# Maxima of |h| by VectorE straight from h, three-tap convolutions shared with ScalarE and Pool in twelve steps, and a last tile in two halves

## The edit

VectorE reduces |h| over four blocks of a quarter window at once, straight from h, for all eight quarters, into eight rows of 256, and the fold is one reduction over the eight. ScalarE's pass that wrote |h| is gone. In the 12 steps 9, 11, 13, 17, 19, 21, 25, 27, 29, 33, 35 and 37 of the 512, ScalarE makes the middle and the right tap, Pool adds them, and VectorE adds the left one. In the last tile the last 16 matmuls are ordered by bank, and each bank is evicted and stored by itself.

```diff
+TWO_TAPS = tuple(k for k in range(9, 40) if k % 8 in (1, 3, 5))
+    def sp_last(e):
+        t = NO - 1
+        for i in range(2):
+            e.wait_ge(v_o, 2 * t + 1 + i)
+            e.dma_start(out=out_h[t * 128:(t + 1) * 128, 512 * i:512 * (i + 1)],
+                        in_=ro[:, (t % 2) * D + 512 * i:(t % 2) * D + 512 * (i + 1)]).then_inc(d_o[t % 2], 16)
+    def pool_taps(e, k):
+        n = two_tap_steps(k)
+        A = tapA[:, (k % 4) * WIN:(k % 4 + 1) * WIN]
+        e.wait_ge(a_A, k + 1)
+        e.wait_ge(a_R, n)
+        e.tensor_tensor(A, A, tapR[:, (n % 4) * WIN:(n % 4 + 1) * WIN], Alu.add).then_inc(p_A, 1)
     def pe_f2(e, v):
...
+        if t == NO - 1 and u >= 12:
+            b, c0 = ((b0, 0), (b1, 512))[u // 14]
+            for hc in range(4 * (u % 2) + 24, 4 * (u % 2) + 28):
+                lhs = n2T[:, (s * HC + hc) * 128:(s * HC + hc + 1) * 128]
+                i = e.matmul(b[:, 0:512], lhs, q2[:, hc * D + c0:hc * D + c0 + 512],
+                             start=False, stop=(hc == HC - 1))
+            i.then_inc(t_f2, 1)
+            return
-    def act_abs(e, Q):
...
+    def act_R(e, k):
+        hc, n = k % HC, two_tap_steps(k)
+        if n > 4:
+            e.wait_ge(p_A, n - 4)
+        e.activation(tapR[:, (n % 4) * WIN:(n % 4 + 1) * WIN], f1bank[f1_slot(k)][:, 2:2 + WIN], Act.Copy,
+                     scale=cwc[:, hc * 3 + 2:hc * 3 + 3]).then_inc(a_R, 1)
+    def dve_tap_last(e, k):
+        bank, c, A, Y = tap_bufs(k)
+        e.wait_ge(p_A, two_tap_steps(k))
+        e.scalar_tensor_tensor(Y, bank[:, 0:WIN], cwc[:, c:c + 1], A, Alu.mult, Alu.add).then_inc(v_Y, 1)
     def dve_max(e, Q):
         w, q = Q // 8, Q % 8
-        if q == 0:
-            return
-        e.wait_ge(a_ab, Q + 1)
...
-            e.tensor_max(mx[:], mx[:], b1 if q % 2 else b0).then_inc(v_m, 1)
+        e.wait_ge(a_h, Q + 1)
+        if q == 0 and w:
+            e.wait_ge(v_fo, w)
+        e.reduce_max(mx8[:, q * WIN:(q + 1) * WIN].rearrange("p (c o) -> p c o", o=1),
+                     h2[w % 2][:, q * 1024:(q + 1) * 1024].rearrange("p (h c) -> p c h", h=4),
+                     AX.X, apply_absolute_value=True).then_inc(v_m, 1)
     def dve_fold(e, w):
-        e.wait_ge(v_m, 7 * w + 7)
-        ch(e.tensor_max(mx[:, 0:512], mx[:, 0:512], mx[:, 512:1024]))
-        cw(e)
+        e.wait_ge(v_m, 8 * w + 8)
         if w:
             e.wait_ge(t_mx, w)
-        e.tensor_max(mf[:], mx[:, 0:256], mx[:, 256:512]).then_inc(v_fo, 1)
+        e.reduce_max(mf[:].rearrange("p (c o) -> p c o", o=1), mx8[:].rearrange("p (q c) -> p c q", q=8),
+                     AX.X).then_inc(v_fo, 1)
     def dve_out(e, t):
...
+            if i and t == NO - 1:
+                e.wait_ge(t_f2, 16 * (t + 1))
...
             if k < STEPS and k % 2 == 1:
                 dve_tap_left(e, k - 1)
-                dve_tap_left(e, k)
-                dve_tap_right(e, k - 1)
-                dve_tap_right(e, k)
+                if k in TWO_TAPS:
+                    dve_tap_right(e, k - 1)
+                    dve_tap_last(e, k)
+                else:
+                    dve_tap_left(e, k)
+                    dve_tap_right(e, k - 1)
+                    dve_tap_right(e, k)
```

More of the change, by code:

```diff
@@ L46, with one_tap_steps, two_tap_steps @@
 CLIP_AHEAD = 2
+TWO_TAPS = tuple(k for k in range(9, 40) if k % 8 in (1, 3, 5))
+def one_tap_steps(k):
+    return sum(m not in TWO_TAPS for m in range(k + 1))
+def two_tap_steps(k):
+    return sum(m <= k for m in TWO_TAPS)
 def silu_at(Q):
@@ L201, in build_nc @@
     y4 = sf("y4", [128, 2 * 4 * WIN])
-    ab4 = sf("ab4", [128, 2 * 4 * WIN])
-    mx = sf("mx", [128, 4 * WIN])
+    tapR = sf("tapR", [128, 4 * WIN])
+    mx8 = sf("mx8", [128, 8 * WIN])
     mf = sf("mf", [128, WIN])
@@ L269, in build_nc @@
     a_h = sem("a_silu")
-    a_ab = sem("a_abs_h")
+    a_R = sem("a_tap_right")
+    p_A = sem("p_taps_added")
     a_s2 = sem("a_s2b")
@@ L434, in sp @@
                 sp_win(e, t // 2 + 2)
-            sp_out(e, t)
+            if t == NO - 1:
+                sp_last(e)
+            else:
+                sp_out(e, t)
             if t + 2 < NO:
@@ L438, in sp @@
         e.wait_ge(d_o[0], 16 * 16)
-        e.wait_ge(d_o[1], 16 * 16)
+        e.wait_ge(d_o[1], 16 * 17)
     def pool_rstd(e, p):
@@ L530, in pool @@
         e.wait_ge(v_r, 64)
+        for k in TWO_TAPS:
+            pool_taps(e, k)
         e.wait_ge(d_r[0], 16 * 16)
@@ L935, in act @@
                 act_A(e, k)
+            if k in TWO_TAPS:
+                act_R(e, k)
             Q = k // 4 - 1
@@ L939, in act @@
                     act_silu(e, Q)
-                if k == silu_at(Q) + 1:
-                    act_abs(e, Q)
             if 0 <= w < NW and j == C_S2:
@@ L1100, in dve_tap_right @@
         bank, c, A, Y = tap_bufs(k)
-        e.wait_ge(v_B, k + 1)
+        e.wait_ge(v_B, one_tap_steps(k))
         if k >= 8 and k % 4 == 0:
@@ L1158, in dve_out @@
         w = t // 2
-        e.wait_ge(t_f2, 16 * (t + 1))
+        e.wait_ge(t_f2, 16 * (t + 1) - 2 * (t == NO - 1))
         e.wait_ge(d_xa[t % 2], 16 * (t // 2 + 1))
```

## The program it belongs to

```python
xn = _layernorm(x)
x = x + attn(xn)  + ffn(xn)          # attn: GLU, 15-tap grouped convolution, W2

def bit_linear(x, w):                # act_quant: 127 / max|x| of each token, rounded
    return einsum('bsd,hd->bsh', act_quant(x), weight_quant(w))   # weights -1, 0, 1

def ffn(x):                          # 1024 -> 4096 -> 1024
    h = bit_linear(x, w1)
    h = depthwise_conv1d(h, conv_w, conv_b)     # 3 taps along the tokens
    h = silu(h)
    return bit_linear(h, w2)         # needs max|h| over the 4096 channels of a token
```

## Baseline

| | before |
|---|---|
| time, median of 2 | 1400.98 us (1400.37 to 1401.60) |
| profiled execution: its own time | 1401.57 us |
| its span (slowest core; 1390.1 to 1400.0 over the cores) | 1400.0 us |
| TensorE busy | 1322.9 us (94%) |
| VectorE busy | 1037.9 us (74%) |
| ScalarE busy | 773.1 us (55%) |
| Pool busy | 573.2 us (41%) |
| granted TensorE clock, mean of a core | 0.989 to 0.995 |

### One profiled run, no edit

One profiled execution on the slowest core, in us unless ns is written; L12 is line 12 of the kernel. 1 busy time (PEld: TensorE's weight loads), 2 busy tenths in 40 slices (PEclk: granted clock), 3 DMA queues, 4 the chain that ended last, 5 costly groups with the idle time before them and its releaser, 6 DMA issues.

```text
span 1400.0 us, 29074 instructions; the slowest of 8 cores (1390.1 to 1400.0 us)
## 1 busy us (share of the span) xinstructions
PE 1322.9 (94%) x9183; PEld 803.3 (57%) x9183; DVE 1037.9 (74%) x1929; ACT 773.1 (55%) x1151; POOL 573.2 (41%) x609
## 2 busy tenths in 40 slices
PE   3799998999999979999999999999999999999998
PEld 1344444444444656666666666666666666666653
DVE  6566565776673587888888788888888888878874
ACT  2357666356556676555555555555555555555540
POOL 5353232576764104324333253343342443334335
PEclk9999999999999999999999999999999999999999
DMA  9989999338957201232133122321332223213223
GB/s 284 315 239 309 316 299 311 128 106 290 281 192 244 103 17 18 74 77 62 46 93 77 47 62 66 87 62 46 77 79 59 62 53 101 63 46 68 72 59 90
DMA packets 86133, 177.86 MB, mean 127 GB/s; under 512 B 40888, under 2 KB 41032, under 8 KB 85984
## 3 DMA queue, kind: packets, MB, share of 16 engines
q1 hardware_dynamic: 63376, 96.88, 21.5%
q10 hardware_dynamic: 17792, 61.77, 14.4%
q0 software_dynamic: 4816, 17.37, 7.9%
HBM read 124.28 MB, written 42.81 MB: 119 GB/s over the span
## 4 chain that ended last, share of the span: by engine, by line
PE 71%; DMA 8%; issue 6%; POOL 6%; DVE 5%; ACT 2%; ACTq 0%; POOLq 0%; DVEq 0%; SPq 0%
PE bk L658 31%; PE bk L676 15%; PE bk L678 8%; PE bT L678 7%; DMA q<-fw2t 4%; DMA q<-fw1t 3%; PE bk L581 2%; PE bk L583 2%; PE bk L641 2%; PE bk L642 2%; POOL stg L481 1%; POOL q L481 1%; POOL lnc L451 1%; DMA q<-W 1%; PE bC L623 1%
## 5 line engine op out<-in xcount | busy, mean ns | idle before, releaser
L658 PE MATMUL bk<-nTw,q 128*128 128x258 bf16 x4096 | 494.8, 273 | 10.9 <-DVE y L1104 10.3
L840 ACT ACTIVATE tapA<-bk,cb_c,cw_c 128x256 f32<-128x256 f32 x512 | 287.5, 562 | 361.6 <-PE bk L658 347.0
L658 PEld LDWEIGHTS bk<-nTw,q 128*128 128x128 fp8e4 x4096 | 398.0, 98 | 111.3 <-issue 18.9
L676 PE MATMUL bk<-q,n2T 128*128 128x512 fp8e4 x1024 | 388.1, 379 | 1.7 <-DVE n2T L1154 1.6
L1097 DVE SCALAR_TENSOR_TENSOR tapA<-bk,cw_c,tapA 128x256 f32<-128x256 f32 x512 | 241.2, 479 | 148.4 <-ACT tapA L840 146.6
L542 POOL TENSOR_TENSOR qt<-h2a,s2b 128x1024 f32<-128x1024 f32 x64 | 157.2, 2462 | 331.4 <-DVE n2T L1154 179.9
L542 POOL TENSOR_TENSOR qt<-h2b,s2b 128x1024 f32<-128x1024 f32 x64 | 158.3, 2484 | 254.6 <-DVE n2T L1154 160.2
L1104 DVE SCALAR_TENSOR_TENSOR y<-bk,cw_c,tapA 128x256 f32<-128x256 f32 x512 | 222.0, 474 | 0.3
L581 PE MATMUL bk<-W1s,xnT 128*128 128x512 bf16 x512 | 199.0, 389 | 7.8 <-DVE W1s L994 5.4
L583 PE MATMUL bk<-W1s,xnT 128*128 128x512 bf16 x512 | 198.5, 388 | 0.0
L678 PE MATMUL bk<-q,n2T 128*128 128x512 fp8e4 x512 | 194.0, 379 | 0.0
(11 more groups left out here) (108 smaller groups left out, 1389.3 us busy)
## 6 DMA issues: line engine op xcount, KB each, us to landing
stg<-fw2t ACTq DMA_DIRECT2D x40, 512.0 KB, 8.1
xr<-xin SPq DMA_DIRECT2D x33, 512.0 KB, 11.4
scr_r<-rt SPq DMA_DIRECT2D x32, 512.0 KB, 4.2
ro<-scr_r SPq DMA_DIRECT2D x32, 512.0 KB, 3.6
ro<-xin POOLq DMA_DIRECT2D x32, 512.0 KB, 5.9
out<-ro SPq DMA_DIRECT2D x32, 512.0 KB, 2.7
q<-fw1t ACTq DMA_DIRECT2D x31, 512.0 KB, 12.5
q<-fw2t ACTq DMA_DIRECT2D x24, 512.0 KB, 15.6
```

Of the source, the lines that this page charges most:

```text
L658: i = e.matmul(bank[:, 0:258], q1[:, kc * HID + hc * 128:kc * HID + (hc + 1) * 128], nTw[:, o:o + 258], start=(kc == 0), stop=(kc == KC - 1))
L676: e.matmul(b0[:, 0:512], lhs, q2[:, hc * D:hc * D + 512], start=(hc == 0), stop=(hc == HC - 1))
L840: e.activation(tapA[:, (k % 4) * WIN:(k % 4 + 1) * WIN], bank[:, 1:1 + WIN], Act.Identity, bias=cbc[:, hc:hc + 1], scale=cwc[:, hc * 3 + 1 ...
```

## Timing with the edit

The edit cost 3.4% of the run time.

The changed kernel takes 1449.84 us (median) against 1401.94 us before, both from runs made side by side: a ratio of 1.0343, 95% interval [1.0332, 1.0355]. It is 3.4% slower, some 48 us, well outside the forecast range. Times are medians of all executions, while each ratio with its interval leaves out those that a lower clock of a die made clearly longer, so it is not always the quotient of two medians.

What follows compares the result with a forecast made beforehand. TensorE was taken to bound the kernel nearly everywhere after attention. In the ramp, 2 us less VectorE work and 2 us less waiting for the middle tap, plus 1 us at the end: 5 us off 1401, so 1396 us, range 1391 to 1401.

Steps and rivals of the forecast that it cites:

- the strided one runs like the contiguous one: Ramp, VectorE: each of two more maxima reductions takes about 1.2 us, if strided access costs the same as contiguous (1.22 us).
- the long stage: From 540 to 1390 us: TensorE busy 846.36 of 850 us, VectorE 687.08; the other maxima change little.
- a slow strided reduction: At half the contiguous rate, 128 reductions add 150 us, using up VectorE's 163 free us: about 1420 us; slower given 0.03.
- The ramp, FFN1 without FFN2: TensorE waits for VectorE's taps there; VectorE does some 2 us less, and waits 2 us less for the middle tap.
- the hop over Pool: In the ramp's two-tap steps: it lengthens the chain of one step, but four banks cover it.
- The end: After the last matmuls: one eviction (0.7 us) and part of the last store go under the matmuls, 1 us.

## Afterwards

### Why the prediction was wrong

The main cause is the new fold and the new maximum of a window's first quarter, both reductions over blocks 1 KB apart, which stand on VectorE in the longest stretch of each window that it runs through without a pause. Each window is 2.9 us longer, 44 us over 15 windows, of 48 us in all; with the old maxima and the old fold put back the kernel took 1403.29 us, ratio 1.00. Cut to two of its eight rows, the fold alone gives 2.3 us a window back (1413.59 us in place of 1449.84); cut to a copy, the first quarter's maximum alone gives 0.9 (1435.70 us). Together that is a little over the 2.9; no run cut both, so that the two draw on the same pause of VectorE, soon after the first quarter's maximum, is argued, not shown.

**The step that failed first: "the strided one runs like the contiguous one".** The prediction priced the new maxima at 1.2 us, from a reduction of a contiguous row of 1,024 elements (1.22 us), and the fold of 2,048 at an estimated 2.2. They took 1.92 and 3.66 us, (3.66 - 1.92) us / 1024 = 1.7 ns for each further element. With neighbours reduced in place of blocks 1 KB apart, as many elements and results took 1.21 and 2.28 us, 1.04 ns for each further element, and the kernel 1405.90 us. The row of a reduction was a fair price for the operation, but not for its access pattern, and no row that the prediction used had that pattern. The Trainium skill, "SBUF — State Buffer", section "Door 1: The DMA port swizzle", has SBUF in lines of 16 bytes, with full bandwidth for consecutive accesses to one line and a penalty for each access that crosses to another; these durations agree in direction, 1.92 us against 1.21 for four floats 1 KB apart or side by side.

**The step behind it: where slack was counted.** The prediction took the long stage, after the first 46 steps, as one with nothing to give or lose, since VectorE was busy 687 of 850 us there, and its sum has no term for the fold and the first quarter's maximum in the windows of that stage. The free time is not where the work was added. In most groups of four steps in mid-window VectorE waits some 1.2 us for the middle tap, and the longer maxima vanish there: with the four middle maxima of each window cut to copies, VectorE did 70 us less from 600 to 1340 us (588.89 busy in place of 658.77), and TensorE's waits and the windows' length stayed the same. Where one window ends and the next begins, VectorE runs for 23 us without a pause of more than 0.2, and TensorE waits there for two things. Its transposes wait for the fold's result itself (13.9 us from 600 to 1340), and FFN1 waits for taps that free its banks and that queue behind the fold and behind the first quarter's maximum (17.2 us); the kernel before had neither wait. Neither step alone makes the loss: with neighbours reduced, at the prices that the prediction had, a window took 56.5 us in place of 56.2; and the 51 us by which VectorE was busier from 600 to 1340 us would have fitted into the 132 us that it had free there before, had they stood anywhere in it. The prediction did name a slow strided reduction as the way to a slower kernel, with TensorE waiting for taps around each fold, but at twice the contiguous price and from VectorE's free time in total, with no sum for its figure of about 1420 us. At 1.6 times the price it came to 1449.84.

**The ramp, FFN1 without FFN2.** Of the 4 us that were to come from it, none came: from the first middle tap to the first fold, 32 of its 46 steps, it went from 50.7 to 52.7 us, and the window behind, which holds the rest of it, lost 4.5 us where the later ones lost 2.8. The taps did leave VectorE (1,012 where there were 1,024), but the maxima cost 1.92 us each. With the middle maxima cut to copies the stretch to the first fold took 49.5 us, with neighbours reduced also 49.5. So the steps whose right tap went to ScalarE and Pool, the missing pass over |h| and quick maxima are worth about 1 us there together; no run shows how that divides. That the hop over Pool is covered held in the changed kernel, where VectorE never waited for Pool's sum, but only beside slow maxima: with neighbours reduced it waited 2.1 us, with the old maxima 5.6, and there these steps lengthened the stretch from 50.7 to 52.5 us.

**The end.** 1 us was forecast from the last tile in halves. With that part alone the stretch from the last fold to the end went from 42.6 to 41.2 us, so this term held in the trace, though the time, 1399.99 us against 1400.08, doesn't show it. In the changed kernel the stretch took 43.6 us, as the slower last fold stands in it.

### What to carry to other kernels

Price an operation by a row with its access pattern as well as its size; where no row has it, put the unknown rate into the sum and not only into the adverse case. Slack is local: before work is added to an engine that is idle 20% of the time, look in the timeline for the longest stretch that it runs through without a pause, and for the other engine that waits for a result made there, and count what lands in it. An operation taken off one engine pays only if what it is handed to isn't late for another reason.

### What the runs showed of the hardware

VectorE's reduction runs at two rates here. Four or eight rows 1 KB apart for each result: 1.92 us for 1,024 elements and 3.66 for 2,048. Neighbours: 1.21 and 2.28 us. Two rows 1 KB apart for each result run at the quick rate: 0.68 us for 512 elements, where an estimate by the neighbours' rate gives 1.21 - 512 x 0.00104 = 0.68. So the distance of 1 KB alone doesn't slow it; of the shapes run here, those with four and eight rows to a result were slow. The Trainium skill, "SBUF — State Buffer", section "Door 1: The DMA port swizzle", puts a penalty on every access that crosses to a new line; with two rows the run shows none, though there too no result's two elements share a line, and the measurement decides. Three rows, or other distances, were not tried.
